# A decoder layer whose two normalising passes move from VectorE to ScalarE, with a new order on all engines

## The diff under test

`(x - mean) * rstd` becomes `x * rstd + shift` with `shift = -mean * rstd`: `shift` is a new one-column GpSimd operation, and the pass over the tile runs on ScalarE as an activation with a scale and a bias for each row. This is done for the norm ahead of self-attention (A) and the one ahead of cross-attention (B). The lists of all engines are written in a new order, with other PSUM banks and other counts of `hold_clock` matmuls. More steps signal a semaphore of their own, so that halves of one step can stand in either order.

```diff
@@ GpSimd @@
+            def do_shiftA(n):
+                pool.wait_ge(sems["rstdA"], n + 1)
+                pool.tensor_scalar(shiftA(n)[:], mvA(n)[:, 0:1], rstdA(n)[:], -1.0, ALU.mult, ALU.mult)\
+                    .then_inc(sems["shiftA"], 1)
...
+            def do_shiftB(n):
+                pool.wait_ge(sems["rstdB"], n + 1)
+                pool.tensor_scalar(shiftB(n)[:], mvB(n)[:, 0:1], rstdB(n)[:], -1.0, ALU.mult, ALU.mult)\
+                    .then_inc(sems["shiftB"], 1)
@@ ScalarE @@
+            def do_xnA(n):
+                act.wait_ge(sems["shiftA"], n + 1)
+                if n >= 2:
+                    act.wait_ge(sems["xn_t_A"], n - 1)
+                act.activation(xnA(n)[:], xin(n)[:], ACT.Identity, bias=shiftA(n)[:], scale=rstdA(n)[:])\
+                    .then_inc(sems["xnA_ready"], 1)
...
+            def do_xnB(n):
+                act.wait_ge(sems["shiftB"], n + 1)
+                act.activation(xnB(n)[:], x1(n)[:], ACT.Identity, bias=shiftB(n)[:], scale=rstdB(n)[:])\
+                    .then_inc(sems["xnB_ready"], 1)
@@ VectorE @@
-            def do_xnA(n):
-                dve.wait_ge(sems["rstdA"], n + 1)
-                if n >= 2:
-                    dve.wait_ge(sems["xn_t_A"], n - 1)
-                dve.tensor_scalar(xnA(n)[:], xin(n)[:], mvA(n)[:, 0:1], rstdA(n)[:], ALU.subtract, ALU.mult)\
-                    .then_inc(sems["xnA_ready"], 1)
...
-            def do_xnB(n):
-                dve.wait_ge(sems["rstdB"], n + 1)
-                if n >= 2:
-                    dve.wait_ge(sems["xn_t_B"], n - 1)
-                dve.tensor_scalar(xnB(n)[:], x1(n)[:], mvB(n)[:, 0:1], rstdB(n)[:], ALU.subtract, ALU.mult)\
-                    .then_inc(sems["xnB_ready"], 1)
@@ VectorE's list, its beginning @@
-            do_negmax(0); do_sub0(0); do_sub1(0); do_xnA(4)
+            do_statsA(3); do_negmax(0); do_mvA(3); do_statsA(4); do_sub1(0); do_sub0(0); do_mvA(4); do_statsA(5)
+            do_mvA(5); do_sumA(0); do_rsumA(0)
             dve.wait_ge(s_w["wgu"], 16)
             weight_sum(wgu_f[:, 1], AX.X, 2)
-            do_sumA(0); do_negmax(1); do_rsumA(0); do_sub0(1); do_sub1(1); do_xnA(5)
+            dve.wait_ge(s_w["wgu"], 16)
+            weight_sum(wgu_f[:, 0], AX.X, 0)
             dve.wait_ge(s_w["wdn"], 16)
             weight_sum(wdn_f[:], AX.XY, 1)
...
+            do_x1(0); do_negmax(1); do_statsB(0); do_sub1(1); do_sub0(1); do_mvB(0)
             weight_scales()
...
@@ TensorE's list, its end @@
-            hold_clock(75, 3)
-            do_xq_t(14); do_up0(14); do_up1(14); do_h_t(13); do_xq_t(15)
-            hold_clock(10, 3)
-            do_down(13); pe.wait_ge(sems["h0_done"], 15); do_up0(15); pe.wait_ge(sems["h1_done"], 15); do_up1(15)
-            hold_clock(34, 7)
+            hold_clock(52, 6)
+            do_xq_t(14); do_up1(14); do_up0(14); do_h_t(13); do_xq_t(15); do_down(13)
+            pe.wait_ge(sems["h1_done"], 15); do_up0(15); pe.wait_ge(sems["h0_done"], 15); do_up1(15)
+            hold_clock(53, 3)
             pe.wait_ge(sems["h0_done"], 16); do_h_t(14)
             hold_clock(15, 7)
-            do_down(14)
-            hold_clock(30, 7)
-            pe.wait_ge(sems["fin_ready"], 15); do_h_t(15)
+            do_down(14); do_h_t(15)
             hold_clock(15, 7)
             do_down(15)
```

More of the change, by code:

```diff
@@ L66 @@
[L66 to L70, removed]
+XT_A = (0, 2, 3, 2, 5, 0, 4, 7, 6, 4, 0, 3, 6, 0, 7, 7)
+QK_1 = (0, 2, 7, 4, 5, 7, 2, 4, 4, 5, 0, 5, 6, 5, 5, 7)
+V_1 = (1, 1, 7, 4, 6, 5, 0, 1, 6, 0, 3, 7, 5, 4, 6, 1)
+SC_A = tuple(score_set(*k) for k in ((4, 1), (0, 1), (0, 1), (0, 1), (0, 1), (1, 1), (1, 1), (0, 1), (0, 1), (2, 1), (0, 1), (1, 1), (1, 1), (1, 1), (2, 1), (3, 1)))
+PT_0 = (2, 0, 2, 0, 6, 5, 0, 7, 1, 4, 5, 6, 3, 6, 0, 4)
@@ new lines @@
+PT_1 = (5, 1, 4, 7, 7, 5, 0, 5, 3, 2, 7, 1, 3, 6, 6, 7)
+PV_A = (5, 1, 4, 6, 7, 5, 2, 7, 1, 4, 5, 6, 7, 6, 0, 4)
+Y_A = (5, 1, 4, 6, 0, 5, 3, 7, 0, 4, 7, 0, 7, 6, 1, 4)
+XT_B = (6, 5, 5, 0, 1, 7, 4, 0, 1, 0, 0, 2, 1, 0, 5, 0)
+Q_2 = (6, 5, 5, 0, 1, 7, 4, 0, 6, 0, 0, 4, 1, 0, 5, 0)
+K_2 = (5, 6, 6, 5, 7, 3, 1, 3, 7, 7, 2, 1, 0, 3, 6, 1)
+V_2 = (1, 3, 7, 0, 1, 0, 4, 2, 0, 6, 7, 3, 5, 3, 2, 6)
+SC_B = tuple(score_set(*k) for k in ((0, 1), (0, 1), (2, 1), (2, 1), (2, 1), (4, 1), (0, 1), (2, 1), (4, 1), (1, 1), (0, 1), (0, 1), (2, 1), (0, 1), (4, 1), (0, 1)))
@@ new lines @@
+PV_B = (4, 1, 7, 0, 1, 1, 4, 1, 5, 5, 1, 0, 7, 7, 5, 0)
+OT_B = (4, 1, 1, 0, 1, 1, 4, 1, 5, 5, 1, 0, 7, 7, 5, 0)
+Y_B = (4, 1, 1, 0, 1, 1, 4, 1, 5, 5, 1, 0, 7, 6, 5, 0)
+XQT = (1, 1, 2, 5, 7, 4, 6, 5, 7, 6, 2, 6, 4, 6, 0, 1)
+UP_0 = ((6, 5), (3, 4), (3, 2), (5, 6), (0, 1), (6, 7), (4, 6), (0, 6), (5, 6), (0, 1), (7, 4), (0, 1), (1, 4), (4, 7), (4, 7), (0, 5))
+UP_1 = ((7, 6), (6, 7), (2, 3), (7, 5), (2, 3), (4, 2), (0, 1), (1, 2), (7, 0), (2, 3), (1, 0), (2, 3), (2, 3), (5, 6), (0, 5), (4, 7))
@@ L73, in decoder_layer @@
+H_T = (6, 1, 3, 6, 1, 2, 7, 7, 7, 7, 5, 2, 5, 6, 0, 5)
+DOWN = (6, 1, 2, 6, 1, 2, 3, 7, 2, 7, 0, 7, 5, 6, 0, 5)
+W_SUM = 6
+BV_T = 4
+BV_Y = 5
 def decoder_layer(nc, xs, ctxT, mask, wq1, wk1, wv1, wo1, wq2, wk2, wv2, wo2, vectors, wgu, wdn,
@@ L173, in decoder_layer @@
         names = """
[L174 to L182, removed]
+            statsA mvA vepsA rstdA shiftA xnA_ready xn_t_A xnT_A_ready k1_done qT_ready kbd0_ready
+            kbd1_ready v1_done v1_00_ready v1_01_ready v1_10_ready v1_11_ready scores_done negmax_ready
+            sub0_done sub1_done expA0_done expA1_done sumA_ready rsumA_ready probN0_ready probN1_ready p_t_0
+            p_t_1 pT0_ready pT1_ready pvA_done oTA_ready yA_done x1_ready statsB mvB vepsB rstdB shiftB
+            xnB_ready xn_t_B xnT_B_ready q2_done qbd00_ready qbd01_ready qbd10_ready k2_done kT0_ready
+            kT1_ready v2_done v2_a_ready v2_b_ready stB_done expB_done clip_done pvB_done rsumB_ready
+            onB_ready o_t_B oTB_ready yB_done yD_ready statsD mvD vepsD rstdD uD_ready x2_ready statsC mvC
+            vepsC rstdC xcC_ready amax_ready xclip_ready xrecip_ready sx_ready xmul_ready sx2_ready xr_ready
+            xq_t xqT_ready up0_done tanh0_done u0_done h0_done hmax0_done up1_done tanh1_done u1_done
+            h1_done hmax1_done hs1_done hs2_done hs3_done hs4_done hd_ready hr_done h_t hT_ready down_done
+            fin_ready""".split()
         sems = {n: sem(n) for n in names}
@@ L377, in _ @@
[L377 to L380, removed]
+            do_vepsA(1); do_rstdA(1); do_shiftA(1); do_vepsA(2); do_rstdA(2); do_shiftA(2); do_vepsA(3)
+            do_rstdA(3); do_shiftA(3); do_vepsA(4); do_rstdA(4); do_shiftA(4); do_vepsA(5); do_probN0(0)
@@ new lines, in _ @@
+            do_probN1(0); do_rstdA(5); do_shiftA(5); do_x1b(0); do_vepsB(0); do_rstdB(0); do_shiftB(0)
+            do_probN0(1); do_probN1(1); do_probN0(2); do_probN1(2); do_x1b(1); do_vepsB(1); do_rstdB(1)
+            do_shiftB(1); do_clip(0); do_vepsB(2); do_rstdB(2); do_shiftB(2); do_vepsA(6); do_rstdA(6)
+            do_vepsA(7); do_rstdA(7); do_shiftA(6); do_shiftA(7); do_vepsA(8); do_rstdA(8); do_shiftA(8)
+            do_vepsD(0); do_probN1(3); do_rstdD(0); do_probN0(3); do_x1b(2); do_clip(1); do_vepsC(0); do_rstdC(0)
@@ new lines, in _ @@
+            do_probN0(4); do_probN1(4); do_vepsB(3); do_vepsD(1); do_rstdD(1); do_rstdB(3); do_shiftB(3)
+            do_x1b(3); do_clip(2); do_vepsC(1); do_rstdC(1); do_vepsA(9); do_rstdA(9); do_shiftA(9); do_clip(3)
+            do_vepsB(4); do_rstdB(4); do_shiftB(4); do_probN0(5); do_vepsD(2); do_rstdD(2); do_probN1(5)
+            do_x1b(4); do_vepsC(2); do_rstdC(2); do_vepsD(3); do_rstdD(3); do_x1b(5); do_vepsB(5); do_rstdB(5)
+            do_clip(4); do_shiftB(5); do_vepsC(3); do_rstdC(3); do_vepsA(10); do_rstdA(10); do_shiftA(10)
@@ new lines, in _ @@
+            do_probN0(6); do_probN1(6); do_vepsA(11); do_rstdA(11); do_shiftA(11); do_vepsD(4); do_rstdD(4)
+            do_clip(5); do_vepsC(4); do_rstdC(4); do_x1b(6); do_vepsB(6); do_rstdB(6); do_shiftB(6); do_vepsD(5)
+            do_rstdD(5); do_vepsA(12); do_vepsC(5); do_rstdC(5); do_rstdA(12); do_shiftA(12); do_clip(6)
+            do_probN1(7); do_probN0(7); do_vepsD(6); do_rstdD(6); do_x1b(7); do_vepsB(7); do_rstdB(7)
+            do_shiftB(7); do_vepsC(6); do_rstdC(6); do_vepsA(13); do_rstdA(13); do_probN1(8); do_probN0(8)
@@ new lines, in _ @@
+            do_kbd0(6); do_kbd1(6); do_hr(0); do_pT1(5); do_v1_11(6); do_v1_00(6); do_hT(0); do_oTA(5)
+            do_v1_01(6); do_kT1(4); do_hr(1); do_kT0(4); do_expA0(6); do_v1_10(6); do_hT(1); do_expB(4)
+            do_v2_a(5); do_v2_b(5); do_expA1(6); do_xqT(2); do_xnT_A(7); do_xnB(5); do_kT1(5); do_kT0(5)
+            do_xnA(9); do_xnT_B(5); do_tanh0(2); do_oTB(4); do_qbd10(5); do_qbd00(5); do_qbd11(5); do_qbd01(5)
+            do_pT0(6); do_tanh1(2); do_expB(5); do_pT1(6); do_kT1(6); do_kT0(6); do_v2_a(6); do_v2_b(6); do_oTA(6)
@@ new lines, in _ @@
```

(115 more changed lines are left out.)

530 lines of the change are left out of this document (203 added, 327 removed).

## What the kernel has to compute

```python
x = x + attn(_layernorm(x), Wq, Wk, Wv, Wo)              # causal softmax
x = x + xattn(_layernorm(x), ctx, mask, Wq, bq, Wk, bk, Wv, bv, Wo, bo, ln_gamma, ln_beta, rs)
x = x + ffn(_layernorm(x), w_gate_up, w_down)
# _layernorm(x) = (x - mean) / sqrt(var + 1e-5)
# xattn ends: delta = clip(rs, 0, 0.3) * (ctx @ Wo.T + bo); (delta - mu) / sqrt(var + eps) * ln_gamma + ln_beta
# ffn: h = bitlinear(x, w_gate_up); a, b = split(h); bitlinear(silu(a) * b, w_down)
# bitlinear(x, w): x rounded to 127 steps of its row's maximum; w rounded to -1, 0, 1 times mean(|w|)
```

## Baseline

| | before |
|---|---|
| time, median of 3 | 298.39 us (296.78 to 298.64) |
| profiled execution: time, span | 297.6 us, 295.7 us |
| granted TensorE clock, mean | 0.994 |
| busy: TensorE matmuls | 273.6 us (93%), 3855 |
| busy: VectorE | 258.8 us (88%), 696 |
| busy: ScalarE | 213.4 us (72%), 469 |
| busy: GpSimd | 125.7 us (43%), 215 |
| chain that ended last | TensorE 39%, VectorE 38%, ScalarE 10%, issue 5%, DMA 5%, GpSimd 1% |

### Its profile

How to read it: one execution, slowest core, us unless ns; L and a number is a source line. 1 busy time by engine, 2 the same in 40 slices (tenths; PEclk the granted TensorE clock), 3 DMA queues, 4 the chain that set the end, 5 groups by cost and what they waited for, 6 DMA issues and landing times.

```text
span 295.7 us, 9519 instructions
## 1 busy us (share of the span) xinstructions
PE 273.6 (93%) x3855; PEld 223.2 (75%) x3872; DVE 258.8 (88%) x696; ACT 213.4 (72%) x469; POOL 125.7 (43%) x215
## 2 busy tenths in 40 slices
PE   6988789999999999799999999899999999979785
PEld 6877577887888788597787788688787786567564
DVE  2569999999699799698998997898998999998991
ACT  2575569788678887786696889579786886655543
POOL 7222367466738225554343542532354624322100
PEclk9999999999999999999999999999999999979999
DMA  7980010001011001001000010000020000001001
GB/s 229 400 349 6 2 37 22 18 5 35 4 23 34 21 20 55 0 21 38 19 29 12 0 40 20 20 0 20 21 55 3 18 3 20 20 1 38 0 20 38
DMA packets 8683, 12.68 MB, mean 43 GB/s; under 512 B 1088, under 2 KB 7232, under 8 KB 8384
## 3 DMA queue, kind: packets, MB, share of 16 engines
q1 hardware_dynamic: 7344, 10.10, 10.3%
q10 hardware_dynamic: 1296, 1.98, 1.9%
HBM read 9.97 MB, written 2.10 MB: 41 GB/s over the span
## 4 chain that ended last, share of the span: by engine, by line
PE 39%; DVE 38%; ACT 10%; issue 5%; DMA 5%; ACTq 1%; POOL 1%; POOLq 0%; DVEq 0%
PE psum L617 12%; PE psum L623 8%; PE psum L629 5%; PE psum L671 3%; PE psum L645 3%; DMA ctx_sb<-in_ctxT 3%; DVE negmax L1018 3%; PE psum L663 3%; DVE wabs L981 2%; DVE hh L1163 2%; DMA xin<-in_xs 2%; DVE hh L1158 2%; DVE hh L1177 2%; DVE sumA L1033 2%; DVE x L1103 2%
## 5 line engine op out<-in xcount | busy, mean ns | idle before, releaser
L299 POOL TENSOR_TENSOR probN<-probA,rsumA 128x512 f32<-128x512 f32 x16 | 17.0, 1062 | 37.1 <-DVE rsumA L1038 37.1
L671 PE MATMUL psum<-wgu_q,xqT 128*128 128x512 bf16 x111 | 28.4, 379 | 3.5 <-issue 0.8
L536 ACT ACTIVATE hr<-hh,codedc,hsc 128x1024 f32<-128x1024 f32 x16 | 19.9, 1242 | 5.2 <-DVE hsc L1206 5.0
L1018 DVE TENSOR_REDUCE negmax<-psum 128x16 f32<-128x1024 f32 x16 | 19.4, 1215 | 3.8 <-PE psum L645 3.8
L677 PE MATMUL psum<-identb 128*128 128x128 bf16 x278 | 20.1, 239 | 2.5 <-POOL roundc L258 2.5
L327 POOL TENSOR_SCALAR probB<-expB,hi_all 128x1024 f32<-128x1024 f32 x16 | 18.1, 1128 | 10.1 <-ACT expB L509 10.0
L671 PEld LDWEIGHTS psum<-wgu_q,xqT 128*128 128x128 bf16 x128 | 11.5, 98 | 13.4 <-DVE hh L1177 0.9
L1033 DVE TENSOR_REDUCE sumA<-probA 128x16 f32<-128x1024 f32 x16 | 19.3, 1208 | 2.4 <-ACT probA L444 2.4
L677 PEld LDWEIGHTS psum<-identb 128*128 128x128 bf16 x278 | 19.1, 109 | 2.7 <-POOL roundc L258 2.4
L663 PEld LDWEIGHTS psum<-vB,probB 128*64 128x64 f32 x512 | 16.2, 138 | 6.5 <-DVE hh L1163 2.3
L332 POOL TENSOR_SCALAR vepsD<-mvD 128x1 f32<-128x1 f32 x16 | 5.8, 360 | 35.4 <-DVE mvD L1090 35.3
(11 more groups left out here) (152 smaller groups left out, 842.5 us busy)
## 6 DMA issues: line engine op xcount, KB each, us to landing
xin<-in_xs SPq DMA_DIRECT2D x16, 128.0 KB, 2.9
wgu_f<-in_wgu SPq DMA_DIRECT2D x1, 2048.0 KB, 14.1
out<-fin SPq DMA_DIRECT2D x16, 128.0 KB, 1.7
ctx_sb<-in_ctxT SPq DMA_DIRECT2D x13, 128.0 KB, 2.2
wdn_f<-in_wdn SPq DMA_DIRECT2D x1, 1024.0 KB, 15.9
vectors_sb<-in_vectors ACTq DMA_DIRECT2D x1, 514.5 KB, 8.4
wv<-in_wv ACTq DMA_DIRECT2D x2, 256.0 KB, 5.5
wk<-in_wk SPq DMA_DIRECT2D x2, 256.0 KB, 5.0
```

Of the source, the lines that this page charges most:

```text
L299: pool.tensor_tensor(probN(n)[:, 0:8], exp_rows(n)[:, 0:8], rsumA(n)[:, 0:8].unsqueeze(2).broadcast_to([P, H // 2, S]), ALU.mult)\
L536: act.activation(hr(n)[:], hh(n)[:], ACT.Identity, bias=codedc[:], scale=hsc(n)[:, 2:3])\
L671: last = pe.matmul(bank(k), x[:, c, :], wgu_q[:, c, f0:f0 + HALF], start=(c == 0), stop=(c == CC - 1))
L1018: dve.tensor_reduce(negmax(n)[:].rearrange("p (r m) -> p r m", r=PC), score_rows(SC_A[n]), AX.X, ALU.max, negate=True)\
```

## Timing with the edit

New time over old: 0.994, so faster.

After the change the kernel takes 295.64 us (median of 8 runs, 294.34 to 296.28) against 297.37 us before (8 runs, 296.74 to 298.64). The ratio is 0.994, 95% interval 0.9918 to 0.9962: a small gain clear of noise, about 1.7 us, where 8 were forecast.

A forecast was written before the change was run, and what follows sets the result against it. TensorE and VectorE were taken to limit the kernel together, neither at its own floor. From 298.4 us, about 7 for VectorE relief and 1 to 3 for the new order, summed as 7 to 9, gave about 290 us, range 282 to 299.

The forecast's parts named there:

- 1 to 3 us of gain by itself: Whole kernel: the new order can interleave halves more freely, put at 1 to 3 us more gain.
- The closing chain of the last tile: End of the kernel, last tile: the chain there takes some 25 us and stays unchanged.
- 17.8 us times VectorE's 38% of the chain, about 7 us: Where the chain runs through VectorE, 38% of it, the 17.8 us of removed passes count in that share: about 7 us.
- Still far below the span: ScalarE: 32 passes of 256 columns at 390 ns, about 13 us, raise 213 to 226 us, far below the span.
- freed VectorE time is worth little where TensorE is 97% busy: Stretches with TensorE busy 97% and more: freed VectorE time gains little there; no separate size given.
- the added GpSimd step: Chain from statistics to transposes: 32 one-column operations of 250 ns, about 8 us, mostly hidden by running tiles ahead.
- The rival named for a slower result: Weight sums in one 6.8 us block before the second tile's maximum; late semaphores; 302 us; slower by over 1%: 0.17.
- late semaphores hold engines at many places: Many places in the in-order lists: with small margins a late semaphore holds an engine; part of the 302 us case.

## Review

### Why the forecast of 290 us was wrong

**The main cause.** The gain from relieving VectorE went into ScalarE's list. With the move alone, in the old order, VectorE had 14.8 us less to do, and the kernel still became slower: 299.5 us, by its ratio of 1.0082 about 2.4 more than before. TensorE's idle time that VectorE ended fell there from 9.0 to 3.2 us, and what ScalarE ended rose from 6.0 to 11.5. With the same kernel's ScalarE copies of queries and keys made plain (without their masks and biases) in twelve tiles, the latter fell to 7.6 us and the time to 295.1, 4.4 us less. In the changed kernel, too, ScalarE is the only engine that clearly pays when relieved alone: 10.3 us less of it gave 293.1 us against 295.6. There 9.3 us less of VectorE (295.2) gave nothing measurable, and 8.5 us less of TensorE nothing in the median (295.8) and about 1 us in the executions at the full granted clock (294.5).

**What the new order did.** It was forecast to add 1 to 3 us of gain by itself. With the two passes put back on VectorE, the new order took 299.7 us, by its ratio of 1.0087 about 2.6 us more than before. The order and the move only pay together. In the new order the move adds only 1.7 us to TensorE's idle time that ScalarE ends, where in the old order it added 5.5; this fits with what the move is worth there, 4.1 us (299.7 to 295.6), of which 1.7 are left against the old kernel.

The closing chain of the last tile, put at some 25 us and unchanged, did change. From the last tile's second residual to the end of the span the old order needs 22.7 us and the new order 18.7, whatever else was edited. Up to that residual the changed kernel is 2.3 us later than the one before (275.3 us against 273.0), partly because 3.5 us of VectorE's work on earlier tiles now lie ahead of it. With the passes put back on VectorE the new order comes to that point at 279.3 us. So the new order gains 4.0 us at the end and loses 6.3 ahead of it, and the move takes back 4.0 of those.

**The step that failed.** "17.8 us times VectorE's 38% of the chain, about 7 us." Three parts of it were wrong. (The sum also slips: 7 and 1 to 3 are 8 to 10, not 7 to 9.)

- *The rate.* A share of the chain is not what a saved microsecond is worth. With 12.4 us of VectorE work taken away at no cost elsewhere (two row maxima read fewer columns in twelve tiles), the old kernel gained 3.1 us, 0.25 us for each.
- *The relief.* VectorE's busy time fell by 10.3 us, not by 17.8. The recorded durations of all its instructions before add up to 304.4 us in 258.8 us of busy time, so neighbours overlap, and removing a pass can free less than its duration. Other passes grew as well: the one that adds the cross-attention result went from 517 to 638 ns in the mean, because four of its 16 instances met GpSimd passes where two had before (below).
- *The cost, put at nothing.* "Still far below the span" was taken as free. ScalarE's passes take 600 ns, not the 390 of a copy, so it got 19.2 us instead of 13; and at 78% busy, with its list fixed, it ended some of the waits that VectorE had ended. The Trainium skill, page "ScalarE: Activation LUTs", section "What ACT_TABLE_LOAD costs", says that each per-partition pointer operand adds about 93 ns to an activation; from its figures an estimate for 256 columns with two of them is 585 ns, and the trace agrees (median 600).

**What was half right.** It was forecast that freed VectorE time is worth little where TensorE is 97% busy. That it is worth little holds in the changed kernel, but TensorE's load is not the reason: halving the query and key projections in twelve tiles moved the median by nothing there (about 1 us at the full granted clock), and 1.6 us in the old order (ratio 0.9945). The Trainium skill, page "Perfetto Trace Analysis", section "Identifying the Most-Contended Engine", calls matmul busy share a poor measure of how close TensorE is to its limit. These two runs agree with it. It was also forecast that the added GpSimd step would mostly be hidden, and so it was: ScalarE waited 2.1 us in all for it ahead of its 16 cross-attention passes.

**The rival named for a slower result**, a late start of the second tile behind the block of weight sums, is seen in the trace (its self-attention result is added at 47.1 us instead of 41.0) but did not decide: the first tile reached its second residual at 61.4 us instead of 82.2, and the end came earlier. Its other part, that late semaphores hold engines at many places, was not tested by itself.

**What stays open.** With all three engines relieved in tiles 0 to 11 the changed kernel took 290.1 us: some 29 us of work off three engines for 5.5. What holds the rest was not separated. The closing stretch is part of it: from the last tile's second residual to the end of the span there are 18.7 us with all three reliefs as without them. The relief on ScalarE was not run without the move, so the cause of the loss rests on it and on the waits together; it also shortens the copies on the way to the scores, so load and latency are not told apart; and where the passes stand in the two hybrid lists was our choice, so the 2.4 and 2.6 us belong to those placements.

### What to carry to other kernels

When work moves between engines whose lists are fixed, price it on the engine that receives it, with the row of the nearest instruction that has the same operands, and ask what waits that engine will end. A chain share is not a rate: take work away for free in one run to learn what a microsecond there is worth, before paying for it elsewhere. A new order and a move should be measured apart and together, since here each lost 0.8 to 0.9% and both gained 0.6%.
